# A new interleaving table for sixteen units on five engines, in an eleven-layer fp32 kernel

**Profile.** How to read it: one execution, slowest core, us unless ns; L and a number is a source line. 1 busy time by engine, 2 the same in 40 slices (tenths; PEclk the granted TensorE clock), 3 DMA queues, 4 the chain that set the end, 5 groups by cost and what they waited for, 6 DMA issues and landing times.

```text
span 2026.3 us, 40330 instructions
## 1 busy us (share of the span) xinstructions
PE 1870.2 (92%) x15974; PEld 1536.8 (76%) x15974; DVE 1445.8 (71%) x4635; ACT 1045.3 (52%) x2155; POOL 384.1 (19%) x646
## 2 busy tenths in 40 slices
PE   4899998899999999789999999978999999898999
PEld 3688875677888878467888887756778898675788
DVE  4744678887666777887776667878676657788764
ACT  1356764543466666533346666744334656655432
POOL 2100123222101122223110102232211011222220
PEclk9699999998999999879999999979999999998999
DMA  7000000000000000000000000000000000000000
GB/s 294 1 1 1 1 2 1 6 12 7 12 6 6 1 2 1 1 7 9 9 17 1 6 1 2 1 7 1 17 6 12 1 6 1 1 1 1 2 1 11
DMA packets 11277, 24.34 MB, mean 12 GB/s; under 512 B 1232, under 2 KB 9936, under 8 KB 10576
## 3 DMA queue, kind: packets, MB, share of 16 engines
q1 hardware_dynamic: 11088, 21.76, 3.0%
HBM read 19.66 MB, written 2.10 MB: 11 GB/s over the span
## 4 chain that ended last, share of the span: by engine, by line
PE 74%; DVE 16%; ACT 4%; POOL 2%; issue 2%; DMA 1%; SPq 0%; DVEq 0%; ACTq 0%
PE ps L781 20%; PE ps L769 19%; PE ps L1352 2%; PE ps L577 2%; PE ps L440 2%; PE ps L590 2%; PE ps L584 1%; DVE y L426 1%; PE ps L1512 1%; PE ps L1373 1%; PE ps L1243 1%; PE ps L1519 1%; PE ps L1251 1%; PE ps L1364 1%; PE ps L1197 1%
## 5 line engine op out<-in xcount | busy, mean ns | idle before, releaser
L409 POOL TENSOR_SCALAR rstd<-mv 128x2 f32<-128x2 f32 (+1 forms) x224 | 55.9, 249 | 1403.4 <-DVE mv L401 1137.9
L781 PE MATMUL ps<-w_moe,e 128*128 128x128 f32 x2304 | 305.2, 278 | 5.4 <-ACT e L852 5.2
L781 PEld LDWEIGHTS ps<-w_moe,e 128*128 128x128 f32 x2304 | 284.4, 192 | 27.5 <-issue 10.9
L852 ACT ACTIVATE e<-ps,w_moe 128x256 f32<-128x256 f32 x576 | 236.7, 476 | 125.8 <-PE ps L769 124.3
L769 PE MATMUL ps<-yT,w_moe 128*128 128x256 f32 x1152 | 295.9, 386 | 3.7 <-DVE x L805 3.4
L769 PEld LDWEIGHTS ps<-yT,w_moe 128*128 128x128 f32 x1152 | 202.4, 191 | 42.4 <-issue 16.4
L781 PE MATMUL ps<-w_ffn,e 128*128 128x128 f32 x1536 | 209.4, 281 | 5.5 <-DVE e L1743 2.7
L781 PEld LDWEIGHTS ps<-w_ffn,e 128*128 128x128 f32 x1536 | 191.3, 193 | 20.3 <-issue 10.8
L769 PE MATMUL ps<-yT,w_ffn 128*128 128x256 f32 x768 | 198.7, 387 | 4.0 <-DVE x L805 3.7
L805 DVE SCALAR_TENSOR_TENSOR x<-ps,w,x 128x128 f32<-128x128 f32 x384 | 114.8, 341 | 99.5 <-PE ps L781 98.8
L448 ACT COPY yT<-ps 128x256 f32<-128x256 f32 x176 | 64.7, 372 | 221.0 <-PE ps L440 220.2
(11 more groups left out here) (361 smaller groups left out, 3733.6 us busy)
## 6 DMA issues: line engine op xcount, KB each, us to landing
w_moe<-w_moe_dram SPq DMA_DIRECT2D x1, 4714.5 KB, 18.7
w_ffn<-w_ffn_dram SPq DMA_DIRECT2D x1, 3152.0 KB, 16.9
ctxv<-ctxv_dram SPq DMA_DIRECT2D x16, 136.0 KB, 2.5
x<-x_dram SPq DMA_DIRECT2D x16, 128.0 KB, 2.3
ctxT<-ctxT_dram SPq DMA_DIRECT2D x16, 128.0 KB, 2.3
out_dram<-x SPq DMA_DIRECT2D x16, 128.0 KB, 1.7
w_const<-w_const_dram SPq DMA_DIRECT2D x1, 1325.5 KB, 5.7
w_lha<-w_lha_dram SPq DMA_DIRECT2D x1, 1088.0 KB, 9.1
```

Source lines behind the costliest of these rows:

```text
L409: now = k.pool_step(g.tensor_scalar(sl.rstd[:, 0:count], sl.mv[:, 0:count, 1], EPS, None, ALU.add))
L781: last = mm(out, sl.e[:, f * 256 + j * P:f * 256 + (j + 1) * P], w[f"W2_{e}"][:, f * P:(f + 1) * P], start=(f == 0), stop=(f == FF - 1 and ...
L852: last = a.activation(sl.e[:, f * 256:(f + 1) * 256], sl.ps[:, (e + h) % 2, (f % 2) * 256:(f % 2 + 1) * 256], ACT.Silu, bias=w["b1"][:, e ...
```

**Old kernel.**

| | us | share of the span |
|---|---|---|
| median of 3 runs (2026.78 to 2030.03) | 2029.16 | |
| the profiled execution | 2028.1 | |
| its span | 2026.3 | |
| TensorE matmuls busy | 1870.2 | 92% |
| TensorE weight loads busy (overlapping) | 1536.8 | 76% |
| VectorE busy | 1445.8 | 71% |
| ScalarE busy | 1045.3 | 52% |
| GpSimd busy | 384.1 | 19% |

**Reference program.**

```python
x = x + _L0_attn_ref(_layernorm(x, axis=-1), ...)     # bin
x = x + _L0_xattn_ref(_layernorm(x, axis=-1), ...)    # mha
x = x + _L0_ffn_ref(_layernorm(x, axis=-1), ...)      # moe: 9 networks
x = x + _L1_attn_ref(_layernorm(x, axis=-1), ...)     # lin
...                                                   # one, tree, lha, mls, fst, ttt, dia
x = x + _L3_ffn_ref(_layernorm(x, axis=-1), ...)      # ffn: 6 networks

# the moe layer
out = jax.nn.silu(xf @ Ws1 + bs1) @ Ws2 + bs2
for e in range(E):
    h = jax.nn.silu(xf @ We1[e] + be1[e]) @ We2[e] + be2[e]
    w = jnp.sum(tg * (ti == e), axis=-1)
    out = out + w[:, None] * h
```

**Modification.** The letters of all five tables are put into another order. Every table keeps its number of letters (2160 for TensorE, 1232, 1824, 352 and 48), and no stage, operation, size or buffer differs, nor what a stage waits for. In TensorE's table the first letter of units e, f, g, h stood at places 446, 513, 572, 674 and stands at 463, 509, 553, 586; the last letter of a, b, c, d stood at 432, 497, 555, 660 and stands at 445, 492, 536, 572. The first letters of m, n, o, p move from 1540, 1643, 1587, 1763 to 1540, 1589, 1631, 1667.

```diff
 ORDER = {
     "pe": """
-abcabdabcacbabacbdabaabcbcaabaabbbacadabaccbabcbacadabdcabcbadababacadabaadabadaabacbbdacacaabadabababcbaabdabad
-cbcabbbaaadabbcababcdaadbbcdcabbcabacbcdbbacbbacabcbdacabcabbdcacacbdccdacabdccdaacbccdcdbcabcaccbccacbaadbaabdc
-cbacadabdcdbcacadadbaddcbadcadbcdcbadcaddccdbdbcbdcdcdaddaaddbbadabbcdadbcdbddbbdcbcbddabacadbdcdabadadcdcbcbcab
-cdbbcadcabdacdcccaddacacdcbdbaabacadbdcdbddabaadacdccdcacdadcdbaaabdabdbaadcacabadadaabacabcacaadcbdddbdcbbdbecc
-bbecbbebcbebdebdebbdcbedbdeebbdcebbdbebbeebdcbdcbcecdecdcecceccdfcecdfececfecdefcfeecfececcecfceceffccedeccefdef
...
-pmnmonpmpnmommmomnmpmmpmpmpnpmnmpomomnmnmmnmonpmpnnponnponnponopnnonnnpnnopnpnopnnpnononpopononopopopopopopopopo
-popopopopoppopopopopoppopppoppop""",
+abcabdabcbacaabbcabaacbcbaabaabdbbacaabaccdbbacbadaabcbaccadbadaabcaaabdacabbacacbbdcdbbabbacabdacadbcdbadcbcbaa
+aadcbabaabaadbdccbdaaacaababaacabcdbbababcbbcbbadcbcbdbadbaccbddcacbadcadbdbdacdcadcbccbadcabccdcdadcbcbacdcbcca
+cdcacbcddbadaadabcacadbdadadbcadcdbdcdadaddbdcdbdadcdcdbacdcabdbbcdabcbacbdcdbadbccaaaabbdadbdcbcdcdbcddcaabbadc
+dccbcaaccdbdbacbbdcdbcdadaadaddcddabcddadabdcdabacccacabcbdaadabaaaaaabbabdcbabcaacddbadabdacaadbabcbacbabbaacbd
+bdcbdcbbbdbcdcebbdbcbebcbdbebdbcecbcbcbcbcdbcdcecdceccdccedcfccececdcdcdcdfcdcecfcdedfdcedefdddfeddedfddgedfedfd
...
+mpmnmmmmmmmnnnponmonmpmompnpmnmpommpnmnonmonmnmnmnopnopnpnnonpnopnonpnonnonpnpnonponoponopnonopoponoopopopopopop
+oopoppopoppoppopppopppopopoppppp""",
...
     "dve": """
-abcadbacbabcdabcbabacdcabdabdabcabcabacababacbacbaacabcddbcbadabaaacbdbbadbdabcdacbdacdcabcabdccbcaacdbcdadaabcd
...
+abdcabcababdcabcababcdbacdabacbacbabacababcbaacbadacbaddcbbdabaaacacdbbacbdabbcdccacbdbcddccaccbdadbadacddabdaaa
...
     "sync": """
-abaacbbdccddefeegffhgghhikiijkkljjllmnopmmnnoopp""",
+abaacbbdccddefeegffhgghhijiikjjlkkllmnommpnnoopp""",
 }
```

More of the change, by code:

```diff
@@ L79 @@
[L79 to L88, removed]
@@ L89 @@
-mlmomnlomomnmnmmnomolmonolnolnlmonmololnmolnmoomnllonnmolomlomnlmnomnlnomnnoomonnopnmonomnpnononmpnpmpnponnnonpo
-nmonmpnonpnmnmnopmopnmnoppnmnonommnnpnpmopmonpmnmpomponpnopmnpmpopnononppopponnmpppnmmmopnpomppnmppnopopppnppnpp
-oppoppnpnnopnnpmppnompnppnoonpmnoopnonopmnpmpnomnopnpooppmpomompnpmoonnmnnpnpmppoppnpnmpnoppnooopnppopnmpmpmpmnm
-pmnmonpmpnmommmomnmpmmpmpmpnpmnmpomomnmnmmnmonpmpnnponnponnponopnnonnnpnnopnpnopnnpnononpopononopopopopopopopopo
-popopopopoppopopopopoppopppoppop""",
-    "act": """
@@ L95 @@
[L95 to L104, removed]
@@ L105 @@
-pnpoomnnonpopmnompmpmonmopnpnpoponnpnnppppopommpmpnmnopnmpnonmpompmpopnnmnppnponpoooonnppnpppooonoppoppopopopopp""",
-    "dve": """
-abcadbacbabcdabcbabacdcabdabdabcabcabacababacbacbaacabcddbcbadabaaacbdbbadbdabcdacbdacdcabcabdccbcaacdbcdadaabcd
-aaadbaaacabaaaadbbdcabdadadaacabbcbaabbdbcaababcbbaabaababcadbbbabaccdcbbccaacacdccbbccbcdcacacadacbbdbbabcbcdac
-baabcddaadcacddbdbaadbadacdcdadcdadabbaacbbddccacdbdcacdadbadbacbcdabdababaccddbcbabdabaadaddbdcccdabcbdcabdbcab
-dacbcccabcddacbdcabacbcadbdabcdbadcccbdcbecbebdebddecddbedcbeceebcdbdededbebdecbddeccddbebcdebcebcdccdcdefdceefc
@@ L111 @@
[L111 to L120, removed]
@@ L121 @@
-noponmomonpnmompomnpnmonoponnmnnnpnopmpopmmonmoopnpppopmpnnpnmmpopopmmpnmpnpoomnonpppmpmnmonpnpnnoppnoponmpnpnmn
-pnpmpopnmopnpnmoomnmnmomnoppopnmmompnpmnppmonmonompnnnpmpomnpnpmpnpononpopopopnnponpopnoppnopnonpoopnponponpooop
-popmpopppoponpopopoppooppoppopop""",
+abcabdabcbacaabbcabaacbcbaabaabdbbacaabaccdbbacbadaabcbaccadbadaabcaaabdacabbacacbbdcdbbabbacabdacadbcdbadcbcbaa
+aadcbabaabaadbdccbdaaacaababaacabcdbbababcbbcbbadcbcbdbadbaccbddcacbadcadbdbdacdcadcbccbadcabccdcdadcbcbacdcbcca
+cdcacbcddbadaadabcacadbdadadbcadcdbdcdadaddbdcdbdadcdcdbacdcabdbbcdabcbacbdcdbadbccaaaabbdadbdcbcdcdbcddcaabbadc
@@ new lines @@
+dccbcaaccdbdbacbbdcdbcdadaadaddcddabcddadabdcdabacccacabcbdaadabaaaaaabbabdcbabcaacddbadabdacaadbabcbacbabbaacbd
+bdcbdcbbbdbcdcebbdbcbebcbdbebdbcecbcbcbcbcdbcdcecdceccdccedcfccececdcdcdcdfcdcecfcdedfdcedefdddfeddedfddgedfedfd
+dddedegdfdedgfegefefeeegehfgefefefhegheehggfefheefheegefghfgfegeefhhfefegfefegfehgfegefeehegegeefgfefgehghgfgfgf
+egeghgffghgfegfhfgfhfegfefhfgfefhfhfhfegfehfgfggffheggehgfhegfggheghghfgehgfgegghhgfgeghgfgegfhfhehghefgfheehhef
+hfhgehfhgehfhehehgehhfehfhghehhghgehghegffhffghgfeefghgfhfehfggeeeeffhehfhgfghghfghgheeffggehhefgggehgfhfegffhgh
@@ new lines @@
+fgheheheehhhegghhhefhehfghefgeggegefgfheehefeeeeeefeffhgfegfehgehehfefeheeghfefgfegffeefefghfhgfhffgfhfghgfifhfg
+fifgfhfifhfgigfggfgffghfghgighgigghggihgjgiggighghghggjighgijghhghjhihihhjhjihhihjhihkjhihjhhhhihkhijhihkjiikjji
+iiiilkjikjijiljikliilkjkijilijlijkijiklijkikijlljijijkijikjijkljikiijilikikikijjklikilkjkjjkikikljkkljijkkjljkjl
+ijkjijljkjijljljkijlkljjijkljkikjiklkljikjiklklklijkklkjkikjklkkliklkjkikjljlillkijkjillijilijlllkljkiljklillili
+ljllikljlilklkljilkikjjljklikjijkjkllikljjikiijijliljlkjklkljlkkliijjkililkkjikklkjjlikjjlkljkilillilililklkllij
@@ new lines @@
+iljlklijikkkikjikjliilijiiiijiiijkjljikjikililjlijlikiiljijkjikjiijjijkljlkjljjjkljmkljkjljkjmjkjljmjjlkmkjmkjkj
+kljkjklkklkmkkklmlkknkkkmmklklkllklknkmknklmlkmlmllnnlnlmllmlnolmllnmlnllllmlomlnlmolmnomnmnmmmomnpomnmnmnpmopmm
+ponmopnmmnpmmonmonompmnomnppnmnmonmnmonopmnommmnmpnmomomomonmpnmnponoonmoomoopnopopnmonnomnpnonnmnpnponmnnpnmpnn
+opmnononponmomopopnmonmopopoopnomponomonoopopomonomponpnpmpopmnonpmmppmnpnmpmopopnpnpmpmpmpopnpmpnoppopmpopmponm
+onnpnoponmmopopnpmnomnonmmnmnpmpnopnopopnppomomnnmopmopoonmoopnpmnonnpopnopmpmmpmppmpoopnppmpmnpopmnmooomonmopmn
@@ new lines @@
+mpmnmmmmmmmnnnponmonmpmompnpmnmpommpnmnonmonmnmnmnopnopnpnnonpnopnonpnonnonpnpnonponoponopnonopoponoopopopopopop
+oopoppopoppoppopppopppopopoppppp""",
+    "act": """
+abacbabccddababcaabbaabcdabcbacaabaabadacbacabbabadbcbcbadabcbdccaccabdabaadcbbadaacaacbbadbabacbcdbabdddccbddbc
+adbdacbabcacddcacaccbaccddbabdcbdaacaacdcdbaabdddbdadbcdcacdcadbadcdbbcbbabcaabadcbdddcababcdbcdaccacdbcdcbbaaad
+addaddcdbcddbcacbbacadacdaabbdbcbacbcdadcbdbabbcddcbdcdbcceebedbcccdbcddcdecefcdfecddfceddfedefdgegdfedegfeeeeef
@@ new lines @@
+ehgfehfheegfefhegfgfefefhfegefgfhegefhfeeggeeggggffghegeghfefeghgffffghhffhghffehgheghefegfghfhfggeegghhgegfhegf
+hgfhfhgeeghfheefehehfhhehghegfghgfehehghffgfgffeeefgehfhhhgefefehggfgehgghfghgffeeheehhhgehhghgfhfegfeefgheghefe
+hfffgfgeghehfghfeffghhfghghgfigifihfggghfghhghigijgjhhgihjighhjhiijihkkhijhkijiiiiijilkjiljliikjijlikjkjijijlijk
+ijkjlikijliikjkikikkkjjklikikljijkljikjjjllkjljlkljljiikklijikjkljlkjkiikkllkikjlilkjkjljlikikljlijiilljilllilki
+jkklkjilijklklkjijijjijkliljllkijijilkikkljkklkjlkjijilililllklikjllkjikjijikliklijijjkjlljkikiljkljjijklljklklm
@@ new lines @@
+kjkmjmljkkkjllmkllkkmnknlkmllnkmllnmmlnlmoolmnlommnmmmmnmponmpnpmmonmpnmononmnmnpnmomnonpmomnpmmnoomomonnooompom
+opmnnomopnnpnnpnonpppomnpnomopmnmonopnponommoopomopnpmpononpnpommopnpmnmmppmnpppmopmonoponmpmopnpoonmnnmnmnpompn
+ppmnmonmponmopooopnoponnmmpmmppoppmponppnomonmmnopmopmmnnnonnopmpomponpnnmnopnpoponpoonpnpopopopnoopoppoppoppopp""",
+    "dve": """
+abdcabcababdcabcababcdbacdabacbacbabacababcbaacbadacbaddcbbdabaaacacdbbacbdabbcdccacbdbcddccaccbdadbadacddabdaaa
+baacabdcaabdddaadacbabbadababacbbdbaaacabbbcbbaadcbbaacacbdcaaabaccbbabdccacdbcbdcacabbdcbccddccadbabacbbccdbdcd
@@ new lines @@
+adaccdadabdcabcbddcdaadadcdcaabdbdadbcaadccababcdbdbacddcadabaadabcdbcdabdbcabdbadaddacacabcabcbdabdcaaadacbccab
+bcabcbadbddacbbacbdbcabccabdbabdabddcbbdcbcbacdcadcbdbddedbcebcdcebceddcbdedccbdcebcebccccbdbecdcdedcfedcfedcdfc
+decdfdcdfddcffedcfecdedfgedfedgfdgeedfdegddfegdgefeeefgheghfhgfhegfhfhgfhehgfhefgfhgffhgehfgefghggegehggggfegehe
+gefegheehfhhehfeefehgheehfhhgeffeefghfefeegffeghfeefgffeegfgehfgffegfggheefeffhfeggehffgehgegffhgfggghhgehfefefh
+ghgfgfgheehghegehfhgeghffghheheheghgehfefhefgheggheeeffghfhfeghgheehfeehefghfhgefhfegfhfehehheggeegfegffhehfgeeh
@@ new lines @@
+eegfggeffgegffehfhhgfehfgefggfefgeffhfehefhhgffhgfgfeghgehfghhfhhifgifghgifgihhgfhihggfhgiifgfggggfhifghghihjgih
+gjihghjghighgjhjghhhgjiigjhjhikhjihjkihjhkiihjhikhjhikikhjikiijilkljlkjlikjljlkljlikjlijkjljkjlkijlkikjkkilkikkl
+kkjiiklikilijkljiilliljiijkliillijliklijijjkiljijijikljjkijikjjiikjklijkjijjkkiljiijjlkkjikiljjklikkijjljkkkllki
+kljijijklkkljlkjilikikliljlkijjklkllililklkiiljijlijlkikliikijjkljljikklliilijilijkjljkliljjkiljilillikikijkkijj
+iljlkiiliikjkikjjkikjjiljkliljljkijkjikjikjjljililljkjjljkkjiklkilkjljllmljmkkjlkmjkmllkjllmkkjlkmmjmkjkkkkjljkl
@@ L124 @@
+klmklnmlklnmklnklmklknlllklnnmknlmknlmonlmlnmolnlommlnlmolnlomommlonmmnpmopnponpmonpnpopnpmonpmnonnopnpomnpmoonm
+oopopmoonooommmpommnpopmmnppmpnmmonmpmpnpmmpmonpmnnmponmnmomnpnnonmmonnmmonompnonmnnopmomomnnnponmompnnopomonmpo
+ononoppmopnnmonmononppopmpmopmompnpomopnnpopmpmmpopomnmpnpmnomompmmopnnopnpnmooppmpmnmmpmnopnponmpnmnompnpmppmom
+omnomonnpmpnopmmmmonomonnomnonmpnppnompnomnonmonomnnpmnpmnpponnpononmopoponppnppnoonponoppopnpoopnonmopnoopoopnp
+poppopopoppppoopopopppnoppopoppp""",
     "pool": """
```

(10 more changed lines are left out.)

**Estimate beforehand.** The prediction took TensorE to set the time, with only its idle time and a little clock to win: 2029 - 22 (hidden waits) - 2 (higher clock) = 2005 us, 8 in 10 between 1978 and 2042.

**After the run.** Change in run time: +0.83%.

| | before | changed table |
|---|---|---|
| median of the timed runs, us | 2029.6 | 2048.43 (2041.97 to 2053.17) |
| ratio, with its 95% interval | 1 | 1.0083 (1.0068 to 1.0099) |
| the profiled execution, us | 2028.1 | 2041.97 |
| its span | 2026.3 | 2040.1 |
| TensorE matmuls busy / idle | 1870.2 / 156.1 | 1876.7 / 163.4 |

What follows compares the result with a forecast made beforehand.

Steps and rivals of the forecast that it cites:

- What bounds the kernel: Between 36 and 1980 us TensorE sets the time, busy 1817.1 of 1944 us; the change can mainly touch its 127 idle us.
- the prediction's premise that no instruction goes away: No instruction is removed, added or resized; only the interleaving of four slots in flight on each engine moves.
- Of the 55.9 us of three named waits, 40% can be hidden: TensorE's waits for normalised y (33.3 us), mls's gate argument (15.5) and expert accumulation (7.1): better order hides 22 us.
- the three clumps: Stretches 304:405, 811:912 and 1317:1418 us, said to hold 55.6 us of TensorE's idle time, where all four slots' short stages meet.
- The spread of the slots is more even: In the new table each group's last slot trails less and the next group starts at nearly the same depth; no separate size.
- 2 us by a higher clock: Better filled stretches run TensorE at a higher granted clock, priced at 2 us saved.
- The 13.8 us for the last early weights stay: TensorE's wait for the last early weights keeps its 13.8 us, since that transfer is the same.
- The way to the other side: Closer slots make VectorE the bottleneck in the three stretches and neighbours: about 25 us more idle, 2054 us; all slower outcomes 0.27.

**Why the prediction was wrong.**

The prediction was 2005 us, between 1978 and 2042, with a chance of 0.63 for faster; measured were 2048.43 us against 2029.6, slower by 0.83%.

**The main cause.** The kernel works on four units of tokens at a time (a slot each), and every engine runs their stages in the order of a table. In the changed table the four units in flight follow each other more closely, so all four are in the light layers (lin to ttt, small matmuls with long chains on VectorE) for 463 us in four stretches, where it was 326 us. There TensorE idles 19% of the time with either table, waiting mostly for VectorE, which is busy 88% of the time (84% with the old table) and has stages whose inputs are ready behind another unit's work in its in-order queue. With all four units light TensorE idled 88.5 us instead of 65.6 us. This was tried with both tables: about 3 us of VectorE work less in each unit's lha layer brought them from 0.83% apart to -0.05% (2019.69 and 2023.2 us), in its mls layer to 0.12% (2020.65 and 2017.67 us), both of them layers of those stretches; the same saving in the mha layer, ahead of them, left 0.42% (2031.57 and 2026.22 us). TensorE's idle time with the changed table was then 6.1 us less, 0.4 us more and 6.5 us more than with the old one; without a cut it was 7.3 us more. Idle time is about half of the loss in the traces; the other half, 6.5 us, is busy time at a lower granted clock, taken up below.

**What bounds the kernel: right on the whole, wrong where it counts.** The prediction said that TensorE sets the time, as it is busy 1817 of 1944 us, and that matches: it is busy 92% of the span in both kernels. It also read that the idle time lies in clumps where VectorE is busy 80 to 88 us of 101, and still took the waits there for ones that an order can hide. In the changed kernel VectorE's amount of work limits those clumps: 3 us less of it in each unit's lha took TensorE's idle time from 163.4 to 150.0 us. With the old table the same saving left the idle time at 156.1 us, so there VectorE's amount of work in lha is not shown to be the limit. Nor did the prediction's premise that no instruction goes away hold to the letter: ScalarE ran 21 table loads less, 27 us of its time, with no gain.

**"Of the 55.9 us of three named waits, 40% can be hidden": the step that failed.** The prediction took 22 us off for the waits for a normalised y, for mls's gate argument and for the expert accumulation, and placed them in the clumps. Of the 55.9 us, 10.6 lie in the first 36 us of the kernel, ahead of the stretch that it counted, and the three clumps hold 22.2 us of the first two waits and none of the third; that the clumps' idle time, 55.6 us, is nearly the same number is chance. The sum of the three waits went from 55.9 to 47.3 us (38.1, 7.5 and 1.7), so 8.6 us were hidden and not 22. But other waits grew, that for lha's queries by 10.1 us, that for ttt's inner norm by 8.4 and, within the row for y, that for the tree layer's y by 14.4, and the total idle time rose by 7.3 us. Taking some waits of a list and pricing them as savings, with no term for what takes their place, is the error. It shows in small where 16 awaited stages in VectorE's row of the changed table were put one place ahead: the very waits shortened (lha's queries 11.5 to 7.0 us, ttt's inner norm 10.5 to 5.5), others grew (mls's gate argument 7.5 to 12.9), and the kernel took 2061.43 us, 0.8% more.

**"The spread of the slots is more even": read from the table, with the wrong sign.** The first letters of units e to h moved from places 446 to 674 to places 463 to 586 of TensorE's row. That is closer, and with it all four units were in the light layers for 463 us instead of 326. The evenness did pay where one to three units are light (27.4 us less idle), and that is what the prediction had in mind; the moments with all four light took back 22.9 us, and those with no unit light 11.7.

**"2 us by a higher clock": wrong sign.** The mean granted clock fell from 0.959 to 0.953, and the busy time for the same instructions rose by 6.5 us. TensorE was granted half of its full clock, 1.2 GHz of 2.4, for 191.1 us in place of 167.3. The busy time of the same matmuls goes with the mean clock over nine traces, among them 1856.9 us at 0.965 (old table, less VectorE work in lha), 1870.2 at 0.959 (before), 1876.7 at 0.953 (changed) and 1886.8 at 0.945 (changed, with 16 stages moved). So the clock's part of the loss in the traces is up to 6.5 of 13.8 us; why the clock fell more was not isolated. It is not the whole: the idle time rose too, and the gap between the tables closed when VectorE alone had less to do in lha, though TensorE's busy time stayed 6.7 us longer with the changed table. A replay of the tables with all durations held at those of the trace before also puts the changed one above, 1944.8 against 1933.4 us, but such a replay gives no gap with the durations of the trace after, so it is weak support.

**"The 13.8 us for the last early weights stay": right**, 13.9 us after.

**The way to the other side was the one that came.** The prediction named closer slots, light layers side by side and VectorE as the bottleneck, gave 2054 us for it, and put all slower outcomes together at 0.27. The places of the first letters and the 88 busy us of VectorE in one clump, both in hand, spoke for it. That 2054 lies near the measured 2048 is in part luck: its 25 us were idle time alone, where the traces have 22.9 us more with all four light but 7.3 in all, and 6.5 us of busy time that it did not name.

**What stays open.** The trace after is the fastest execution of that kernel, so 5 of the 19 us between the medians lie in executions that no trace shows. The 11.7 us with no unit light were seen and not tried. No table with the old spacing of the units and the new order otherwise was run. The saving in mha, which touches no moment with all four light, closed half of the 0.83%; its traces put that into the busy time (1869.6 us with either table) and not into the idle time (6.5 us apart), and why is open. Whether lha has a part of its own beyond being light-layer work is not settled: the lha and mls pairs differ by 0.17%, less than their intervals.

**What to carry to other kernels.**

When a table or a priority only moves work, don't price the waits that it may hide; count the states that it creates (how many streams are in their light part at once) and multiply the time in each state by that state's idle rate before. Here the rates were 19% with four light, 6% with three, 3% with two and 2% with one. With the times of the changed kernel, which only its trace gave, they come to a loss of 13 us, the time with none light left out; the list of waits promised a gain of 22, and 7 us of idle time were lost. The sign comes out right and the size does not, as with one to three light the changed table idled 22.8 us where the rates give 39. A wait for a stage of a nearly full in-order engine need not be a misplaced stage: what is put ahead pushes another one back, and sixteen swaps of neighbours, each for an awaited stage, cost 0.8% here.

**What the runs showed that was not expected.**

The same 3 us of VectorE work in each unit is worth different amounts to two tables of the same stages: 1.3% in lha with the changed table (1.0083 to 0.9954), 0.4% with the old one (0.9959), and 0.1% in mha with the old one (0.9988), against 0.5% in mha with the changed one (1.0030). In the old table the cut in lha left TensorE's idle time at 156.1 us; its trace is shorter by 13.3 us of busy time alone, at a mean granted clock of 0.965 in place of 0.959.
